# Scatter matmul of a graph kernel: one tile of eight as a rounded part and a rest, one-hot rows in four pieces

## What was changed

Tile 0 of each chunk is no longer multiplied as float32. ScalarE copies its products into HI, in the rounded format F32R; VectorE subtracts HI from the products into LO, also F32R; TensorE multiplies both with the one-hot rows in F32R. The subtraction for chunk k - 1 stands behind the fourth of the 16 products of chunk k. The one-hot rows of the next group, made in one go before, are made in four pieces, one in each chunk.

```diff
+        HI = sb("HI", [P, 2, CW], F32R)
+        LO = sb("LO", [P, CW], F32R)
...
+            def low(k, c):
+                dve.wait_ge(high_ready, k + 1)
+                dve.sem_inc(waited_v, 1)
+                nc.vector.tensor_tensor(LO[0:EP, :], PR[0:EP, c % 2, 0, :], HI[0:EP, c % 2, :].bitcast(F32), ALU.subtract).then_inc(low_ready, 1)
...
                     for j in range(PC):
+                        if j == PC // 4:
+                            if (half, c) == (0, 0):
+                                with dve.If(turn > 0):
+                                    low(g * NC - 1, NC - 1)
+                                    dve.sem_inc(waited_v, 1)
+                            else:
+                                low(g * NC + c - 1, c - 1)
                         ins = nc.vector.tensor_tensor(PR[0:EP, c % 2, :, j * EXT:(j + 1) * EXT], ...)
...
             groups(dve, products)
+            dve.wait_ge(chunk_done, NG * NC + 1)
+            dve.sem_inc(waited_v, 1)
+            low(NG * NC - 1, NC - 1)
...
-            def group_onehots(g, slot):
+            def group_onehots(g, slot, c):
                 lo, hi = bounds(act, span[slot])
-                with act.If(hi - lo > 1):
-                    with act.If(hi - lo < 3):
-                        onehot(g, second_of(span[slot]), slot, 1)
-                    act.reg_add(made, made, 0)
-                onehot(g, lo, slot, 0)
-                act.sem_inc(first_ready, 1)
+                if c < 2:
+                    with act.If(hi - lo > 1):
+                        with act.If(hi - lo < 3):
+                            onehot(g, second_of(span[slot]), slot, 1, c)
+                        act.reg_add(made, made, 0)
+                else:
+                    onehot(g, lo, slot, 0, c - 2)
+                if c == 3:
+                    act.sem_inc(first_ready, 1)
+
+            def high(k, c):
+                act.wait_ge(products_ready, k + 2 * NC + 1)
+                act.sem_inc(waited_a, 1)
+                nc.scalar.copy(HI[0:EP, c % 2, :], PR[0:EP, c % 2, 0, :]).then_inc(high_ready, 1)
...
                     if half == 0:
                         if c == 0:
                             windows_of(act, span[1], g + 1)
-                            group_onehots(g + 1, 1)
                         else:
                             seed(c - 1, 1)
+                        group_onehots(g + 1, 1, c)
...
                     extra_windows(g, c, half)
+                    if (half, c) == (1, NC - 1):
+                        with act.If(turn < NG // 2 - 1):
+                            high(g * NC + c + 1, c + 1)
+                            act.sem_inc(waited_a, 1)
+                    else:
+                        high(g * NC + c + 1, c + 1)
...
                                 onehot = S[0:EP, half, which, j, :]
-                                nc.tensor.matmul(bank, onehot, PR[0:EP, c % 2, j, :], start=False, stop=True, skip_group_check=True)
+                                if j > 0:
+                                    nc.tensor.matmul(bank, onehot, PR[0:EP, c % 2, j, :], start=False, stop=True, skip_group_check=True)
+                                else:
+                                    pe.wait_ge(low_ready, g * NC + c + 1)
+                                    for part in (HI[0:EP, c % 2, :], LO[0:EP, :]):
+                                        nc.tensor.matmul(bank, onehot.bitcast(F32R), part, start=False, stop=True, skip_group_check=True)
```

More of the change, by code:

```diff
@@ L971, in messages_block @@
         iota_made, iota_ready, negated = sem("iota_made"), sem("iota_ready"), sem("negated")
-        products_ready = sem("products_ready")
+        products_ready, high_ready, low_ready = sem("products_ready"), sem("high_readyb"), sem("low_readyb")
         seeded, chunk_done, stored, cleared = sem("seeded"), sem("chunk_done"), sem("stored"), sem("cleared")
@@ L1130, in second_of @@
                 return act.snap(other, min_val=1, max_val=NT - 1)
[L1132 to L1147, removed]
@@ L1149, in group_onehots, with onehot @@
-            def group_onehots(g, slot):
-                lo, hi = bounds(act, span[slot])
-                with act.If(hi - lo > 1):
-                    with act.If(hi - lo < 3):
-                        onehot(g, second_of(span[slot]), slot, 1)
-                    act.reg_add(made, made, 0)
-                onehot(g, lo, slot, 0)
-                act.sem_inc(first_ready, 1)
+            def onehot(g, w, slot, which, part):
+                at = act.snap(made, min_val=0, max_val=2 * PAIRS)
+                tiles = slice(part * (G // 2), (part + 1) * (G // 2))
+                for j in range(G // 2):
+                    ins = nc.scalar.activation(SQ[0:EP, j, :], iota_w[0:EP, bass.ds(w * P, P)], ACT.Square, bias=negdst[0:EP, bass.ds(g * G + tiles.start + j, 1)])
+                ins.then_inc(squares, 1)
+                act.wait_ge(squares, at + 1)
+                act.sem_inc(waited_a, 1)
+                last = nc.scalar.activation(S[0:EP, slot, which, tiles, :].bitcast(F32R), SQ[0:EP, :, :], ACT.Relu, bias=1.0, scale=-1.0)
+                last.then_inc(squares_read, 1)
+                act.wait_ge(squares_read, at + 1)
+                act.sem_inc(waited_a, 1)
+                act.reg_add(made, made, 1)
@@ new lines, in group_onehots @@
+            def group_onehots(g, slot, c):
+                lo, hi = bounds(act, span[slot])
+                if c < 2:
[9 more added lines that the diff above has]
+                act.wait_ge(products_ready, k + 2 * NC + 1)
+                act.sem_inc(waited_a, 1)
+                nc.scalar.copy(HI[0:EP, c % 2, :], PR[0:EP, c % 2, 0, :]).then_inc(high_ready, 1)
@@ L1167, in _ @@
             windows_of(act, span[0], 0)
-            group_onehots(0, 0)
+            for c in range(NC):
+                group_onehots(0, 0, c)
+            high(0, 0)
             act.wait_ge(cleared, 1)
@@ L1204, in extra_windows @@
                     with act.Fori(lo + 1, hi) as w:
-                        onehot(g, w, slot, 1)
+                        for part in range(2):
+                            onehot(g, w, slot, 1, part)
                         nc.scalar.copy(other_bank[:, c, :], columns(w, c)).then_inc(extra_ready, 1)
@@ L1232, in group @@
                             windows_of(act, span[1], g + 1)
-                            group_onehots(g + 1, 1)
                         else:
                             seed(c - 1, 1)
+                        group_onehots(g + 1, 1, c)
                     else:
                         with act.If(turn < NG // 2 - 1):
+                            act.reg_add(ahead_g, turn * 2, 2)
+                            following = act.snap(ahead_g, True, min_val=2, max_val=NG - 2)
                             if c == 0:
-                                act.reg_add(ahead_g, turn * 2, 2)
-                                following = act.snap(ahead_g, True, min_val=2, max_val=NG - 2)
                                 windows_of(act, span[0], following)
-                                group_onehots(following, 0)
                             else:
                                 seed(c - 1, 0)
+                            group_onehots(following, 0, c)
                             act.sem_inc(waited_a, 1)
                     extra_windows(g, c, half)
+                    if (half, c) == (1, NC - 1):
+                        with act.If(turn < NG // 2 - 1):
+                            high(g * NC + c + 1, c + 1)
+                            act.sem_inc(waited_a, 1)
+                    else:
+                        high(g * NC + c + 1, c + 1)
             groups(act, group)
```

## The computation

```python
x1 = x_nodes[src].reshape(-1, 16, 32)
x2 = x_edges.reshape(-1, 16, 32)
contrib = path_coeffs[None, :, None] * x1[:, i1, :] * x2[:, i2, :]   # 64 paths
edge_out = zeros.at[:, i3, :].add(contrib)
out = zeros.at[dst].add(edge_out.reshape(-1, 512))
x = _layernorm(x + out)
```

## Where the time went without the edit

| | before |
|---|---|
| median of 3 runs | 1624.9 us |
| profiled execution | 1625.85 us |
| its span | 1624.1 us |
| mean granted TensorE clock | 0.954 |
| TensorE busy, whole span | 1456.8 us (90%) |
| VectorE busy | 939.7 us (58%) |
| ScalarE busy | 500.3 us (31%) |
| line 1279, message matmuls, recorded passes | 1352, 597.9 us busy |
| line 1280, one-column close of a window, from 1000 to 1580 us | 113, mean 167 ns |
| line 654, VectorE 128x512 subtraction of the expert stage | 240, mean 686 ns |
| line 1185, ScalarE copy, 128x512 | 80, mean 588 ns |

### Profiler output for the unedited kernel

How to read it: one execution, slowest core, us unless ns; L and a number is a source line. 1 busy time by engine, 2 the same in 40 slices (tenths; PEclk the granted TensorE clock), 3 DMA queues, 4 the chain that set the end, 5 groups by cost and what they waited for, 6 DMA issues and landing times. The chain is left out here.

```text
span 1624.1 us, 26859 instructions
## 1 busy us (share of the span) xinstructions
PE 1456.8 (90%) x6104; PEld 788.0 (49%) x6115; DVE 939.7 (58%) x2471; ACT 500.3 (31%) x1031; POOL 391.2 (24%) x314
## 2 busy tenths in 40 slices
PE   7999999999997999998899419999999999999960
PEld 6988784444443555554455204444444444444420
DVE  7988531111101555555666356777777767667778
ACT  3011210000001545445444122224343544544410
POOL 0000004000001122222121173453544434534200
PEclk7999999999998999999999859999999999999985
DMA  4000242312123243333233163454454543543401
GB/s 136 0 0 0 101 173 86 101 47 97 39 91 121 78 127 93 117 98 113 91 111 99 34 175 111 137 163 129 150 145 130 146 139 120 151 133 111 147 14 63
DMA packets 96777, 167.27 MB, mean 103 GB/s; under 512 B 36379, under 2 KB 36630, under 8 KB 96666
## 3 DMA queue, kind: packets, MB, share of 16 engines
q1 hardware_dynamic: 50970, 90.27, 16.6%
q0 software_dynamic: 45696, 75.84, 16.4%
HBM read 139.83 MB, written 26.07 MB: 102 GB/s over the span
## 5 line engine op out<-in xcount | busy, mean ns | idle before, releaser
L1279 PE MATMUL psb<-PR,S 125*128 125x512 f32 x1352 | 597.9, 601 | 28.3 <-issue 27.9
L1279 PEld LDWEIGHTS psb<-PR,S 125*128 125x128 f32 x1352 | 249.0, 191 | 338.6 <-issue 338.0
L1034 POOL DMA_INDIRECT X<-x_mid,IDX x160 | 257.4, 1609 | 61.0 <-issue 42.7
L1093 DVE TENSOR_TENSOR PR<-X,shared_kept 125x256 f32 x640 | 218.0, 416 | 88.7 <-PE psb L1280 79.0
L1093 DVE TENSOR_TENSOR PR<-X 125x256 f32 x640 | 218.3, 416 | 80.0 <-PE psb L1280 75.9
L654 DVE TENSOR_TENSOR RL<-H,RH 128x512 fp32r<-128x512 f32 x240 | 152.5, 686 | 121.1 <-ACT RH L405 89.8
L647 DVE TENSOR_TENSOR AG<-ps,BB 128x512 f32<-128x512 f32 x40 | 27.6, 690 | 239.7 <-PE ps L846 239.7
L846 PE MATMUL ps<-W,shared_kept 128*128 128x512 f32 x320 | 142.4, 598 | 0.0
L846 PE MATMUL ps<-W,XT 128*128 128x512 f32 x320 | 140.6, 592 | 0.0
L764 PE MATMUL ps<-W 125*128 125x128 bf16 x1960 | 122.8, 220 | 0.0
L764 PEld LDWEIGHTS ps<-W 125*128 125x128 bf16 x1960 | 119.4, 99 | 2.1 <-issue 0.4
(11 more groups left out here) (199 smaller groups left out, 1295.4 us busy)
## 6 DMA issues: line engine op xcount, KB each, us to landing
shared_kept<-in_edge_attr SPq DMA_DIRECT2D x10, 2000.0 KB
X<-in_edge_attr SPq DMA_DIRECT2D x10, 2000.0 KB
hidden<-H SPq DMA_DIRECT2D x40, 256.0 KB, 2.0
W<-in_Wl SPq DMA_DIRECT2D x8, 1024.0 KB, 6.1
W<-in_Wr SPq DMA_DIRECT2D x8, 1024.0 KB, 8.8
BB<-in_bl SPq DMA_DIRECT2D x28, 256.0 KB, 3.2
counts<-X SPq DMA_DIRECT2D x10, 640.0 KB, 3.0
X<-x_mid,IDX POOLq DMA_INDIRECT x160, 7.2
```

What stands on the lines that cost most here:

```text
L1034: nc.gpsimd.indirect_dma_start(out=X1[0:EP, half, j, :], out_offset=None, in_=dram["x_mid"], in_offset=bass.IndirectOffsetOnAxis(ap=IDX[0: ...
L1093: ins = nc.vector.tensor_tensor(PR[0:EP, c % 2, :, j * EXT:(j + 1) * EXT], X1[0:EP, half, :, bass.ds(off[j], EXT)], X2[half][0:EP, :, bass ...
L1279: nc.tensor.matmul(bank, onehot, PR[0:EP, c % 2, j, :], start=False, stop=True, skip_group_check=True)
```

## On the chip

The edit cost 2.4% of the run time.

The kernel got slower: 1663.8 us (median of 4 runs, 1661.9 to 1666.8) against 1624.7 us (4 runs, 1623.7 to 1627.0). The ratio is 1.0235, with a 95% interval from 1.0222 to 1.0249. The profiled execution has a span of 1661.5 us (1624.1 before).

The account below looks back on a forecast made before the run. The prediction took TensorE's matmul passes in the message stage as the bound. Saving 31 us on the tile, less 4 for VectorE and 2 for ScalarE, gave 25 us less: 1600 us, between 1590 and 1614.

Parts of the forecast that it names:

- TensorE sets the end: Message stage: TensorE's chunks stand start to start in the chain of waits, 6.97 us each where a group touches one window.
- The tile saves 0.26 to 0.40 us: TensorE's first tile of each chunk falls from 0.86 to 0.46-0.60 us, saving 21 to 32 us in 80 chunks.
- All of it lies on the path: Message stage: the whole TensorE tile saving, 21 to 32 us in 80 chunks, shortens the kernel; 31 us taken.
- VectorE hands back some 4 us: VectorE's added subtraction, 0.69 us a chunk, makes one-window chunks about 6.7 us, about half of all, returning some 4 us.
- ScalarE: I allow 2 us: ScalarE's extra copy, 0.6 us a chunk, and its later one-hot rows were together allowed 2 us of loss.
- The strongest way to the other side: ScalarE's rounding comes late, VectorE stands 1.5 us every chunk, one-window period about 7.4 us; about 1642 us; slower given 0.07.

## Looking back

### Why the prediction was wrong

The main cause of the slowdown: at each turn of the group loop ScalarE stops for 5.8 to 7.6 us, and the rounded copy of tile 0, new in ScalarE's queue behind this stop and behind a second stop or a piece of one-hot rows, came up to 4.6 us after VectorE had asked for it. VectorE stood nine times, 30.3 us in all; TensorE ran dry for 1.9 to 4.1 us at each of these turns, 29.9 us in all, and behind six of the nine gaps its granted clock was 0.65 to 0.83. When only this copy was put first at the loop turn, the time fell from 1663.8 to 1637.6 us; with the subtraction behind the twelfth product instead of the fourth it fell to 1636.9 us; with both, to 1626.5 us, level with the kernel before (1625.3 us beside it).

The parts, between medians: before 1624.7 us; the pair of rounded products with ScalarE's copy, without a subtraction, -10.5 us (1614.2); VectorE's subtraction with hardly a wait in it, +12.3 us (1626.5); the late copy, +37.3 us (1663.8). Together they are +39.1 us; the forecast had -31, +4 and +2 us in their place.

- "TensorE sets the end" held before the change: 1.1 us idle in 599 us. It was no longer so after it, 50.3 us idle in 634.7 us.
- "The tile saves 0.26 to 0.40 us": right. The chunk's matmuls went from 6.95 to 6.56 us, 0.39 us. The forecast took 31 us for it, and 84 such tiles give 33 us.
- "All of it lies on the path": this failed too. With the subtraction left out the kernel gained 10.5 us. TensorE was busy 28 us less, but idle 14.4 us more. Where a group touches one window, the two buffers make a loop: VectorE starts 0.54 us after TensorE's close, works 5.45 us, TensorE begins 1.05 us after the last product, and its chunk takes 6.58 us, 13.6 us for two chunks. With 6.95 us for the matmuls, and VectorE's start 0.44 us after the close as the kernel before has it, the same sum gives 13.9 us, two chunks of the kernel before (6.97 us each). So TensorE and this loop were level before the change, and of the 0.39 us saved only about 0.2 us a chunk arrive there.
- "VectorE hands back some 4 us": the mechanism was right, the term mis-sized. The step counted VectorE's path as ready when its last product ended. In the trace its last product of a chunk ended at 1065.89 us and TensorE's first matmul on it began at 1066.95 us, 1.06 us later. The forecast period of a one-window chunk was 6.7 us; two of them took 13.97 us, 6.99 us each, no less than before the change. TensorE paused 0.6 to 1.0 us at 22 places, 17.7 us, in the kernel after. The subtraction's own price was 12.3 us.
- "ScalarE: I allow 2 us": this is the step whose failure turned the sign. It added the copy's 0.6 us to a mean load and looked for lateness in the one-hot rows. The rows in pieces cost nothing (1625.8 us with them alone). The copy is the first thing in ScalarE's queue that VectorE needs within the same chunk, and the queue had a stop of 7.07 us and one of 3.72 us in the timeline of the kernel before. They were not weighed, as nothing that mattered waited for them then. Measured 37.3 us.
- "The strongest way to the other side" named this mechanism, ScalarE's rounding late and VectorE standing, and 1642 us. It put 1.5 us on every chunk; in fact the wait came nine times and was 3.4 us in the mean (30.3 / 9). The time was 22 us above that. Some 12 us of that go with the clock, which the forecast did not reckon with: behind a gap of 4.12 us thirteen passes took 8.92 us, where fourteen take 6.25 us, and TensorE was busy 584.5 us in the stage against 572.2 us in the kernel with both edits. Slower had a chance of 0.07.

What stays open: the loop of the two buffers is worked out from rows; no run changed its delays alone, and how the 14.4 us of new idle time without the subtraction divide between it and the copy was not separated. Nor is it known why TensorE was busy only 28 us less in that kernel, where 84 tiles save 33 us. How much of the late copy is due to ScalarE's stops and how much to the one-hot pieces ahead of it at four turns is not separated either; when the copy was moved to the start of the turn, the four waits of VectorE that were left, 11.0 us, all stood behind such a piece.

### What to carry to other kernels

Before an engine that was off the path is given something that a busy engine needs within the same step, look through its timeline for its longest stops, not at its mean load: a stop of 7 us cost nothing until something short stood behind it. Then choose the consumer's place so that it asks as late as the data allows, and the producer's place ahead of any loop turn or skipped branch; here these two edits gave back 37 us. When two engines hand two buffers to each other, add up the whole loop, with the time from the last product to the first matmul, 0.9 to 1.1 us here: if it is level with the busy engine, as it was here before the change, a shorter step on that engine alone brings only part of what it saves. Even with the copy in time the change only came out level with the kernel before.

### What the runs showed of the hardware

- An engine's stop at a loop's turn: ScalarE stood 5.8 to 7.6 us at each turn in the kernels before and after. At the first turn of the kernel after the chain gives 6.35 us of it to "issue" and then the loop's own line:

```profile
1030.70 6.35 issue
1037.04 0.03 ACTq L998
```

In this stretch three packets moved on an instruction queue, in a DMA view of 1030.7 to 1037 us of the kernel after (packets, MB, share of 16 engines):

```profile
q0 software_dynamic: 615, 0.85, 53.1%
q1 hardware_dynamic: 151, 0.31, 17.9%
q14 instruction: 3, 0.02, 1.3%
```

The Trainium skill, in "Runtime: NRT & Kernel Launch", section "Instruction fetch mechanics", says that a taken branch whose target is not in the current window "forces a DMA fetch of the target page before execution can continue". The packets and the 6.35 us agree with that. Whose instructions the packets carried is not shown, and no run here took the fetch away, so that it is the cause of the stop is not shown either.

- Such a stop can appear on another engine by a small edit: VectorE had 2.8 to 5.8 us at each turn only in the kernel whose subtraction waited on another semaphore and read another tile, and where TensorE had one wait more.
- A pair of F32R products on 512 columns, 0.47 us, stands for one float32 product of 0.86 us. That held behind fourteen float32 passes too, at full clock (6.56 against 6.95 us for the chunk).
- TensorE began 0.9 to 1.1 us after VectorE's last product where it was waiting for it, and 0.92 us of pause appeared even where that product had ended 0.14 us before TensorE ran dry.
- Behind pauses of 4.0 to 4.1 us TensorE's granted clock was 0.65 to 0.83 over the next 9 us, and the mean of the stage was 0.97. The length of the pause alone does not settle it: behind 3.2 us it was 1.00, behind 1.9 us, with a pause of 0.9 us just before, 0.67. In the kernel with both edits, whose gaps were 1.6 us at most, the stage stayed at 1.00.
